# A graph network's check for rarer edge types: reduced over partitions on GpSimd instead of on TensorE and VectorE

### What does this kernel compute?

```python
def _L2_gnn_ref(hidden, adj, a0, a1, a2, a3):
    def edge_score(a):
        s = jnp.einsum('bid,bjd->bij', hidden * a, hidden)
        return jax.nn.leaky_relu(s, LEAKY_SLOPE)
    e0, e1, e2, e3 = (edge_score(a0), edge_score(a1), edge_score(a2), edge_score(a3))
    alpha = jnp.where(adj == 1, e0, NEG_INF)
    alpha = jnp.where(adj == 2, e1, alpha)
    alpha = jnp.where(adj == 3, e2, alpha)
    alpha = jnp.where(adj == 4, e3, alpha)
    alpha = jax.nn.softmax(alpha, axis=-1)
    return jnp.matmul(alpha, hidden)

# layer 0: graph attention, 1: attention with 8 heads, 2: the above, 3: graph attention
h = jnp.maximum(_layernorm(x, axis=-1), 0.0)
x = x + _L0_gnn_ref(h, adj, ...)          # and so on, one layer after another
```

### What does the change do?

The maximum over the partitions is taken by GpSimd, by one `partition_all_reduce` from `over_one` into a new tile `over_one_all`, and a GpSimd copy turns it into the integer. TensorE's step `census` and its bank go, VectorE's `count_types` goes, and GpSimd gets the step `count_types` between the `rstd` of layer 2 and the `rstd` of layer 1. ScalarE's `edge_rest` moves from the end of its list to the place behind layer 1's `relu`, one step into the next pass of the list. All other steps keep their order.

```diff
 PE_ORDER = [
-    (2, "census"), (2, "edge", 2), (2, "edge", 0), (2, "edge", 3), (2, "edge", 1), (2, "edge_rest"), (1, "turn", 1, 0),
+    (2, "edge", 2), (2, "edge", 0), (2, "edge", 3), (2, "edge", 1), (2, "edge_rest"), (1, "turn", 1, 0),
...
 DVE_ORDER = [
...
-    (2, "edge_mask"), (1, "elu_add", 0), (1, "elu_scale", 2), (1, "stats", 1, 1), (2, "count_types"), (1, "stats", 1, 0),
-    (1, "elu_merge", 1), (1, "elu_add", 1), (1, "stats", 1, 2), (1, "stats", 1, 3), (1, "moments", 1),
+    (2, "edge_mask"), (1, "elu_add", 0), (1, "elu_scale", 2), (1, "stats", 1, 1), (1, "stats", 1, 0), (1, "elu_merge", 1),
+    (1, "elu_add", 1), (1, "stats", 1, 2), (1, "stats", 1, 3), (1, "moments", 1), (2, "edge_take", 2),
...
 ACT_ORDER = [
-    (3, "relu", 1), (3, "turn_copy", 1, 0), (3, "turn_copy", 1, 1), (3, "hi", 0), (4, "edge_exp", 0), (3, "hi", 1),
+    (3, "relu", 1), (4, "edge_rest"), (3, "turn_copy", 1, 0), (3, "turn_copy", 1, 1), (3, "hi", 0), (4, "edge_exp", 0),
...
-    (3, "edge_scale"), (2, "elu_parts", 3), (2, "elu_parts", 2), (3, "edge_rest"),
+    (3, "count_over_one"), (2, "elu_parts", 0), (3, "relu", 2), (2, "elu_parts", 1), (3, "turn_copy", 2, 1),
+    (3, "turn_copy", 2, 0), (3, "edge_scale"), (2, "elu_parts", 3), (2, "elu_parts", 2),
 ]
 POOL_ORDER = [
-    (3, "rstd", 0), (5, "rstd", 3), (4, "edge_clear"), (3, "convert"), (4, "rstd", 2), (3, "rstd", 1), (3, "add_bias"),
+    (3, "rstd", 0), (5, "rstd", 3), (4, "edge_clear"), (3, "convert"), (4, "rstd", 2), (4, "count_types"), (3, "rstd", 1),
+    (3, "add_bias"),
 ]
...
+                    if name == "count_types":
+
+                        seen = pool.to_reg(graph * 3) if not isinstance(graph, int) else graph * 3
+                        summed = pool.to_reg(graph + 1) if not isinstance(graph, int) else graph + 1
+                        counted.wait_with(pool, graph, consts_chain, 1)
+                        nc.gpsimd.partition_all_reduce(over_one_all[:, :], over_one[:, :], P,
+                                                       bass.bass_isa.ReduceOp.max).then_inc(census_chain, 1)
+                        pool.wait_ge(consts_chain, 1)
+                        pool.wait_ge(census_chain, summed)
+                        if not isinstance(graph, int) or graph > 0:
+                            pool.wait_ge(types_seen, seen)
+                        nc.gpsimd.tensor_copy(more_types[:, :], over_one_all[:, :]).then_inc(types_counted.sem, 1)
...
-                    if name == "count_types":
-
-                        if not isinstance(graph, int) or graph > 0:
-                            dve.wait_ge(types_seen, graph * 3)
-                        census_turned.wait(dve, graph)
-                        nc.vector.reduce_max(more_types[0:1, :], banks[bank_of["census",]][0:1, 0:P],
-                                             AX).then_inc(types_counted.sem, 1)
...
-                    if name == "census":
-                        counted.wait(pe, graph)
-                        nc.tensor.transpose(await_empty(pe, now, step)[:, 0:P], over_one[:, :].to_broadcast([P, P]),
-                                            ident[:, :]).then_inc(census_turned.sem, 1)
```

More of the change, by code:

```diff
@@ L82 @@
     (2, "moments", 2), (1, "elu_scale", 0), (1, "elu_scale", 1), (1, "elu_merge", 0), (1, "elu_scale", 3),
-    (2, "edge_mask"), (1, "elu_add", 0), (1, "elu_scale", 2), (1, "stats", 1, 1), (2, "count_types"), (1, "stats", 1, 0),
-    (1, "elu_merge", 1), (1, "elu_add", 1), (1, "stats", 1, 2), (1, "stats", 1, 3), (1, "moments", 1),
-    (2, "edge_take", 2), (2, "edge_take", 0), (2, "edge_take", 3), (0, "stats", 0, 1), (2, "edge_take", 1),
-    (2, "edge_rest"), (0, "stats", 0, 3), (2, "edge_max", 0), (2, "edge_max", 3), (2, "edge_max", 1), (2, "edge_max", 2),
+    (2, "edge_mask"), (1, "elu_add", 0), (1, "elu_scale", 2), (1, "stats", 1, 1), (1, "stats", 1, 0), (1, "elu_merge", 1),
+    (1, "elu_add", 1), (1, "stats", 1, 2), (1, "stats", 1, 3), (1, "moments", 1), (2, "edge_take", 2),
+    (2, "edge_take", 0), (2, "edge_take", 3), (0, "stats", 0, 1), (2, "edge_take", 1), (2, "edge_rest"),
+    (0, "stats", 0, 3), (2, "edge_max", 0), (2, "edge_max", 3), (2, "edge_max", 1), (2, "edge_max", 2),
     (0, "stats", 0, 0), (2, "edge_slope", 0), (2, "edge_neg"), (2, "edge_slope", 2), (1, "lo", 0), (2, "edge_slope", 3),
@@ L118 @@
-    (3, "probs_copy", 1, 0, 2), (3, "probs_copy", 1, 2, 2), (3, "probs_copy", 1, 0, 3), (3, "probs_copy", 1, 1, 3),
-    (3, "probs_copy", 1, 2, 3), (2, "outer", 0, 0), (2, "outer", 0, 1), (3, "spread_copy", 1), (3, "count_over_one"),
-    (2, "elu_parts", 0), (3, "relu", 2), (2, "elu_parts", 1), (3, "turn_copy", 2, 1), (3, "turn_copy", 2, 0),
-    (3, "edge_scale"), (2, "elu_parts", 3), (2, "elu_parts", 2), (3, "edge_rest"),
+    (3, "relu", 1), (4, "edge_rest"), (3, "turn_copy", 1, 0), (3, "turn_copy", 1, 1), (3, "hi", 0), (4, "edge_exp", 0),
@@ new lines @@
+    (3, "hi", 1), (4, "edge_exp", 2), (4, "edge_exp", 3), (4, "edge_exp", 1), (4, "edge_copy_odd", 3),
+    (4, "edge_copy_odd", 1), (3, "hi", 2), (3, "hi", 3), (2, "relu", 0), (3, "row_exp", 0, 0, 1), (3, "row_exp", 0, 0, 0),
+    (3, "row_exp", 0, 1, 1), (3, "row_exp", 0, 3, 0), (3, "probs_copy", 0, 0, 1), (3, "probs_copy", 0, 1, 1),
+    (3, "probs_copy", 0, 0, 0), (3, "row_exp", 0, 2, 0), (4, "relu", 3), (2, "turn_copy", 0, 0), (2, "turn_copy", 0, 1),
+    (3, "probs_copy", 0, 2, 0), (4, "turn_copy", 3, 0), (4, "turn_copy", 3, 1), (3, "row_exp", 0, 3, 2),
@@ new lines @@
+    (3, "row_exp", 0, 1, 0), (3, "row_exp", 0, 2, 1), (2, "copy_features", 0, 0), (3, "row_exp", 0, 0, 2),
+    (4, "copy_features", 3, 0), (4, "copy_features", 3, 2), (4, "copy_features", 3, 1), (4, "copy_features", 3, 3),
+    (3, "row_exp", 0, 1, 2), (3, "probs_copy", 0, 1, 0), (3, "row_exp", 0, 2, 2), (3, "row_exp", 0, 3, 1),
+    (3, "probs_copy", 0, 2, 1), (4, "weigh_exp", 3), (3, "row_exp", 0, 3, 3), (4, "outer", 3, 0),
+    (3, "probs_copy", 0, 1, 2), (4, "outer", 3, 3), (4, "outer", 3, 2), (3, "probs_copy", 0, 0, 2),
@@ new lines @@
+    (2, "copy_features", 0, 2), (3, "row_exp", 0, 1, 3), (3, "row_exp", 0, 0, 3), (3, "probs_copy", 0, 2, 2),
+    (2, "copy_features", 0, 3), (2, "copy_features", 0, 1), (3, "probs_copy", 0, 1, 3), (4, "outer", 3, 1),
+    (3, "row_exp", 0, 2, 3), (3, "row_exp", 1, 0, 0), (3, "probs_copy", 0, 0, 3), (3, "probs_copy", 0, 2, 3),
+    (3, "row_exp", 1, 1, 0), (3, "row_exp", 1, 3, 0), (3, "probs_copy", 1, 0, 0), (3, "row_exp", 1, 2, 0),
+    (3, "row_exp", 1, 0, 1), (2, "weigh_exp", 0), (3, "probs_copy", 1, 1, 0), (2, "outer", 0, 2), (3, "row_exp", 1, 2, 1),
@@ new lines @@
+    (3, "row_exp", 1, 1, 1), (3, "probs_copy", 1, 2, 0), (3, "probs_copy", 1, 2, 1), (3, "probs_copy", 1, 0, 1),
+    (3, "spread_copy", 0), (3, "row_exp", 1, 3, 1), (3, "probs_copy", 1, 1, 1), (3, "row_exp", 1, 1, 2),
+    (3, "row_exp", 1, 0, 3), (3, "row_exp", 1, 2, 2), (3, "row_exp", 1, 0, 2), (3, "row_exp", 1, 3, 2),
+    (2, "outer", 0, 3), (3, "row_exp", 1, 1, 3), (3, "row_exp", 1, 2, 3), (3, "row_exp", 1, 3, 3),
+    (3, "probs_copy", 1, 1, 2), (3, "probs_copy", 1, 0, 2), (3, "probs_copy", 1, 2, 2), (3, "probs_copy", 1, 0, 3),
@@ L122 @@
+    (3, "probs_copy", 1, 1, 3), (3, "probs_copy", 1, 2, 3), (2, "outer", 0, 0), (2, "outer", 0, 1), (3, "spread_copy", 1),
+    (3, "count_over_one"), (2, "elu_parts", 0), (3, "relu", 2), (2, "elu_parts", 1), (3, "turn_copy", 2, 1),
+    (3, "turn_copy", 2, 0), (3, "edge_scale"), (2, "elu_parts", 3), (2, "elu_parts", 2),
 ]
 POOL_ORDER = [
-    (3, "rstd", 0), (5, "rstd", 3), (4, "edge_clear"), (3, "convert"), (4, "rstd", 2), (3, "rstd", 1), (3, "add_bias"),
+    (3, "rstd", 0), (5, "rstd", 3), (4, "edge_clear"), (3, "convert"), (4, "rstd", 2), (4, "count_types"), (3, "rstd", 1),
@@ L134 @@
 BANK_TABLE = {
-    "census": {(): 1},
     "edge": {(2,): 5, (0,): 6, (3,): 2, (1,): 7},
@@ L352, in gnn_stack_kernel @@
         over_one = sb("over_one", [P, 1], F32)
+        over_one_all = sb("over_one_all", [P, 1], F32)
         more_types = sb("more_types", [P, 1], I32)
@@ L416, in gnn_stack_kernel @@
         peak_turned = {l: done(PE_ORDER, "peak", l) for l in (0, 3)}
-        census_turned = done(PE_ORDER, "census")
         gathered = {l: done(PE_ORDER, "gather", l) for l in (0, 3)}
@@ L445, in gnn_stack_kernel @@
         output_added = done(DVE_ORDER, "output_add")
-        types_counted = done(DVE_ORDER, "count_types")
+        types_counted = done(POOL_ORDER, "count_types")
         edge_masked = done(DVE_ORDER, "edge_mask")
@@ L482, in gnn_stack_kernel @@
         rest_chain = sem("rest_chain")
+        census_chain = sem("census_chain")
         rest_passed = Passed(nc, ctx, "rest_passed")
@@ L495, in emptied @@
                 return (elu_parts_ready, ("elu_parts", args[1])) if args[0] == 0 else (result_ready, ("result", args[1]))
-            if name == "census":
-                return types_counted, ("count_types",)
             if name == "qk":
```

### What did one profiled run look like?

The page is one execution under the profiler, slowest core; times in us unless marked ns, Lnnn a source line. Parts: engine busy times, 40 slices in busy tenths (PEclk is TensorE's granted clock), DMA queues, the critical chain, the costliest instruction groups (busy, mean ns, idle before and its releaser), DMA issues. The chain is left out here.

```text
span 2999.9 us, 65689 instructions
## 1 busy us (share of the span) xinstructions
PE 2829.9 (94%) x21620; PEld 2160.5 (72%) x21620; DVE 2343.8 (78%) x6234; ACT 2271.9 (76%) x5250; POOL 349.1 (12%) x362
## 2 busy tenths in 40 slices
PE   5899999999999999999999999999999999999985
PEld 3677777777777777777777777777777787777764
DVE  3687788888778888778888778888778888778873
ACT  2788777888777888777888777888777888777872
POOL 1011110111110111110111110111110111110100
PEclk8999999999999999999999999999999999999997
DMA  2223221222221222221222221222221222221210
GB/s 74 71 72 85 72 85 40 68 77 84 70 84 38 66 77 84 70 84 38 66 77 84 70 84 38 66 77 84 70 84 39 66 77 84 70 84 41 58 64 8
DMA packets 223949, 204.74 MB, mean 68 GB/s; under 512 B 82304, under 2 KB 199296, under 8 KB 223872
## 3 DMA queue, kind: packets, MB, share of 16 engines
q1 hardware_dynamic: 221664, 201.66, 22.7%
q10 hardware_dynamic: 2208, 2.10, 0.2%
HBM read 103.03 MB, written 50.33 MB: 51 GB/s over the span
## 5 line engine op out<-in xcount | busy, mean ns | idle before, releaser
L831 ACT ACTIVATE row_scores<-row_scores,rowmin 128x512 f32<-128x512 f32 x1024 | 736.6, 729 | 34.0 <-DVE rowmin L1041 33.6
L1041 DVE CUSTOM_DVE_ANT_0 row_scores<-bank,mask 128x512 f32<-128x512 f32 x1024 | 674.6, 686 | 58.5 <-PE bank L1191 19.3
L1185 PE MATMUL bank<-ident,row_scores 128*128 128x128 f32 x4096 | 552.2, 275 | 4.8 <-DVE z_hi L968 2.8
L1185 PEld LDWEIGHTS bank<-ident,row_scores 128*128 128x128 f32 x4096 | 470.3, 141 | 89.2 <-issue 30.6
L840 ACT COPY attend_probs<-bank 128x512 f32<-128x512 f32 x768 | 420.0, 588 | 8.3 <-PE bank L1185 4.5
L718 POOL TENSOR_TENSOR rstd<-veps,minus_half 128x4 f32<-128x4 f32 x128 | 130.2, 1017 | 2518.3 <-DVE veps L952 2518.3
L1191 PE MATMUL bank<-ks,qs 96*128 96x512 f16 x1024 | 340.7, 382 | 7.1 <-DMA ks<-head_parts 4.0
L779 ACT ACTIVATE hs<-xs,norm_bias,rstd 128x256 f32<-128x256 f32 x384 | 199.0, 591 | 178.3 <-POOL norm_bias L721 178.3
L1279 PE MATMUL bank<-attend_probs,values 128*32 128x128 f32 x8192 | 268.2, 276 | 0.0
L1191 PE MATMUL bank<-wh,back_probs 128*128 128x257 f32 x1024 | 251.1, 389 | 9.9 <-DVE back_probs L984 9.9
L1191 PE MATMUL bank<-w_scored,hT 128*128 128x258 f32 x1024 | 251.5, 389 | 2.8 <-ACT hT L790 1.3
(11 more groups left out here) (105 smaller groups left out, 4544.6 us busy)
## 6 DMA issues: line engine op xcount, KB each, us to landing
adj_in<-in_adj SPq DMA_DIRECT2D x32, 1024.0 KB, 6.8
qs<-head_parts SPq DMA_DIRECT2D x192, 128.0 KB, 3.0
ks<-head_parts SPq DMA_DIRECT2D x192, 128.0 KB, 2.8
x_new<-in_x SPq DMA_DIRECT2D x32, 512.0 KB, 3.8
head_parts<-hi SPq DMA_DIRECT2D x64, 256.0 KB, 2.1
head_parts<-lo SPq DMA_DIRECT2D x64, 256.0 KB, 2.4
adjc<-adjc SPq DMA_DIRECT2D x32, 512.0 KB, 7.4
adjT<-adjT SPq DMA_DIRECT2D x32, 512.0 KB, 2.8
```

The source lines that it names most:

```text
L831: nc.scalar.activation(row_scores[:, slot], row_scores[:, slot], ACT.Exp, scale=-1.0, bias=rowmin[:, gr, n:n + 1], accum_out=row_den[:, gr ...
L1041: nc.vector.tensor_tensor_reduce(out=row_scores[:, slot_of(gr, hh, t)], in0=banks[bank_of["scores", gr, hh, t]][:, :], in1=mask[0][:, t], ...
L1185: last = nc.tensor.transpose(bank[:, t * P:(t + 1) * P], src(t), ident[:, :])
```

### How fast was the old version?

| | before |
|---|---|
| time, median of 3 runs | 3000.3 us (2997.23 to 3004.21) |
| the profiled execution's own time | 3001.66 us |
| span of the profiled execution | 2999.9 us |
| TensorE matmul, busy | 2829.9 us (94%) |
| VectorE, busy | 2343.8 us (78%) |
| ScalarE, busy | 2271.9 us (76%) |
| GpSimd, busy | 349.1 us (12%), 362 instructions |
| granted TensorE clock, mean | 0.987 |

### What was expected?

A chain across engines, not TensorE (busy 94%), was taken as the limit where the change acts. Removed steps counted 0, GpSimd's work fitted its idle time, ScalarE's load should hide: no change, 3001 us, range 2991 to 3014 us.

### Faster or slower?

New time over old: 1.0685, so slower.

The changed kernel took 3206.02 us (median of 4 runs, 3204.05 to 3210.42) against 3001.55 us for the kernel before (median of 4 runs): a ratio of 1.0685, 95% interval [1.0666, 1.0703]. That is 204 us, or 6.4 us for each of the 32 graphs.

What follows compares the result with a forecast made beforehand.

Steps and rivals of the forecast that it cites:

- 3 to 7 us, which fits: GpSimd between layer 2's and layer 1's rstd: one-column reduction over partitions estimated at 3 to 7 us, within 9.94 us idle.
- the strongest way to the other side: GpSimd's reduction with copy takes 12 us, layer 1's rstd 2 us late per graph, about 3065 us; slower by over 0.2%: 0.33.
- the transpose on TensorE and the maximum on VectorE: Removed steps of 0.27 and 0.26 us: 17 us if both stood on the path, counted 0 because both engines await ScalarE.
- GpSimd's idle time of 9.94 us: GpSimd free from 1485.1 to 1495.0 before layer 1's rstd: claimed as room for the reduction and a small copy.
- ScalarE's load of the integer: Between relu and the copy of layer 1's turned features: 0.28 us, should hide; 0 to 0.3 us a pass, at most 10 us.

### Why was the prediction wrong?

The forecast was 3001 us, no change, with a range up to 3014 us; the kernel took 3206 us.

**The main cause.** GpSimd changes its configuration ahead of the reduction over partitions, and again ahead of the next power, which computes rstd (one over the standard deviation in a layer norm). In the pass that was read it stood still for 5.77 us ahead of the reduction and 6.96 us behind the cast to the integer. With reduction and cast, that held it for 13.4 us (1585.65 to 1599.08) in a place where it has 9.94 us until layer 1's rstd is due. Layer 1's rstd came 3.5 us late in that pass (3.3 to 4.6 us over 31 passes, 3.7 in the median), ScalarE's relu and TensorE's transposes with it, and TensorE lost another 2.9 us to the clock (2.7 us a graph over the span). With the reduction alone replaced by a plain copy the kernel took 3000.16 us (1.0007 of before). With the copy and 14.0 us of ordinary GpSimd work in that place it took 3220.37 us.

The Trainium skill, in "GPSIMD Engine Reference", section "Instruction dispatch", says that the first call of a freshly loaded GpSimd kernel pays for loading its code, about 6 us by its figure, with no instruction visible in the profile. The trace is near that figure on the way in, with 5.6 us from the configuration instruction (1585.8) to the reduction (1591.43); on the way back to the power it measured 7.0 us (1592.1 to 1599.08), and there the measured time counts. Here a standstill came ahead of each of the 32 reductions (189.0 us in all) and ahead of 31 powers behind them (218.9 us). That the standstill is a load of code is not shown by the trace: the core's DMA engines moved nothing from 1585.5 to 1591.4 (0 GB/s). What the runs show is the configuration instruction, the standstill behind it and what the delay costs.

**The step that failed: "3 to 7 us, which fits".** GpSimd's hold was mis-sized. It was estimated at 3 to 7 us from the 1.01 us of a power, as if an operation cost only its own duration; it measured 13.4 us, of which the reduction is 0.38. An operation that the kernel did not use yet has a price that no row of the kernel before can give. That the reduction might outlast its room (12 us, 3065 us in all) was named as the strongest way to the other side. The hold did outlast the room (13.4 us in the pass that was read), but not because the reduction is long: the standstills around it, which the prediction does not have, make up 12.7 us of that. So the 12 us came near the measured hold by luck.

**The price of a late rstd was missing a part.** That other way was priced at 2 us late x 32 = 64 us, one for one. A rstd that came 1.87 us late, by ten ordinary powers on GpSimd in that place, cost 129 us, so 4.0 us a graph. In one pass of that kernel TensorE idled 2.65 us ahead of the transposes, and its granted clock then fell to 0.50. Against the kernel with a plain copy in place of the reduction, which has the same matmuls, TensorE's idle time ahead of the transposes grew by 57.9 us there and its busy time by 70.8 us. In the changed kernel they grew by 117.8 and 86.4 us: more than two fifths of the loss are slower matmuls. The Trainium skill, in "TensorE: Matmul & The Clock Gate", section "What's actually happening", says that the throttled state is the default and that activity lifts it. The trace agrees: the granted clock is 0.50 from about 1603 to 1609 behind 4.31 us of idle TensorE, and 1.00 again from 1610, with TensorE at its matmuls in between.

**What held.** That the transpose on TensorE and the maximum on VectorE are worth nothing, since both engines wait for ScalarE right behind them: in the pass that was read TensorE's wait ahead of the edge scores grew from 0.38 to 0.50 us and VectorE's ahead of its next merge from 0.80 to 0.99. With both steps gone and a plain copy in place of the reduction, the time was 1.0007 of before, interval [0.9997, 1.0016]. That GpSimd's idle time of 9.94 us is the room and layer 1's rstd is what comes late. And that ScalarE's load of the integer hides behind relu: it ran at 1600.6 to 1601.1 in the pass that was read, and the copy of the turned features started at 1603.79 behind TensorE.

### What carries over to other kernels?

Before a rare operation goes to GpSimd, ask which operations stand ahead of it and behind it in GpSimd's list: here a reduction over partitions among powers and copies cost 5.8 us of standstill ahead of it and 7.0 us ahead of the next power, for an operation of 0.38 us. Placed in an idle time of about 48 us, which holds the standstills, the same reduction was nearly free (1.0010 of before), so look for such a place first. And price a delay ahead of TensorE together with what its clock does behind it: 1.87 us of delay cost 4.0 us a graph here.

### What did the runs show of the hardware?

- Not every GpSimd operation asks for the change. The cast to the integer followed the reduction without a standstill (1591.93, 0.12 us behind the reduction's end), and only the power behind it was preceded by a configuration instruction. A reduction right behind GpSimd's convert had its standstill too (6.08 us). Two reductions in a row had one standstill ahead of the first, none between them.
- The change back is begun as soon as GpSimd's sequencer gets to it, and does not wait for the operand of the operation that needs it. With the reduction placed in GpSimd's idle time of about 48 us it was begun at 1534.5, and the power that needs it ran at 1575.99, released by VectorE.
- A VectorE operation on 128x4 elements (the leaky relu of the edge maxima) took 0.15 to 0.16 us in the kernel before, and 2.34 us in the median of the 32 graphs in the changed one. In the pass that was read it took 2.35 us and ended at 1605.54; GpSimd's addition of the bias had run from 1602.60 to 1605.52. That the two held each other up is not shown by a run of its own, and TensorE was not waiting for it.
